# Moving the second query-key projection behind the guard transpose and the score matmuls in an attention and mixture-of-experts tower

## The chip, the cores and the metric

The kernel runs on one core of a Trainium2 chip. The metric is the device time of one execution in microseconds. The five engines are PE (TensorE), DVE (VectorE), ACT (ScalarE), POOL (GpSimd) and SP (SyncE); each works through its own list of instructions in order and meets the others at semaphores.

## The reference

Sixteen sequences of 128 tokens with 192 features pass through an embedding, an attention block with 12 heads of 16, and a switch mixture of experts with 16 experts, 64 places per sequence and expert.

```
h = layer_norm(sum of five table rows + two sin(tau * w + b) terms)
q, k, v = split(layernorm(h) @ qkv_w.T + qkv_b)
q, k = rms_norm(q), rms_norm(k)
out = softmax(q k^T / sqrt(16)) v
h = h + out @ proj_w.T + proj_b
normed = rms_norm(layernorm(h)); expert = argmax(normed @ w_router)
h = h + layernorm(h) + prob * (expert output, or normed where no place is left)
```

## The kernel before, in words

The work has an opening (table rows, sines), a stage of turns that does the embedding norm, the attention and the router for the 8 pairs of sequences, a planning part, and a last stage of 20 tiles of expert work. The change touches the stage of turns only.

In the turns four pairs are in flight. `turns` calls `pe_turn(t)`, `act_turn(t)`, `dve_turn(t)` and `pool_turn(t)` for t = 0 to 11, and each of these is an order written out by hand for its engine. A pair i has two sequences, u = 0 and 1. "Turn t" below is a turn of PE, and it is marked by the start of gs(t-2,1), its score matmuls for the guard.

The steps that matter, with their lines:

- `qk(i,u)` (L1290, matmuls at L1276 and L1277) projects queries and keys of one sequence into PSUM bank `psum_q[u]`.
- `squared(i,u)` on ACT (L594) squares them, `sqr(i,u)` on DVE (L921) sums the squares by head, `hn(i)` (L928 to L942, eight short instructions) makes the inverse roots for both sequences at once, and `mu(i,u)` (L949) scales and writes `qk_pad`.
- `tq` and `tk` on PE (L1317, L1309) transpose the scaled queries and keys; ACT copies them (L613, L606).
- `gs(i,u)` on PE (L1333) computes all scores into `psum_s`, three banks that both sequences use in turn. `gd(i,u)` on DVE (L957) takes the maximum of each row (the guard), `tg` on PE (L1339) transposes it, `guard_in` on ACT (L618) copies it negated, `sT` on PE (L1347) computes the scores again, transposed, and `sub` (L1356) adds the negated guard. `exp_scores` on ACT (L623) takes the exponentials; only then may the next `gs` write `psum_s`.
- `at` (L1373), `tp` (L1381), `to` (L1270, L1271) and `pr` on PE, with `pv_in` and `oT_in` on ACT and `od` on DVE (L966, L968), carry the attention to its projection. `vv` projects the values.
- `tn`, `lg` on PE and `cm`, `exp_logits` (L652, ACT), `cc` (L1020, L1022) and `un` (L1029, both DVE) are the router and the plain output of a pair one turn older; `first_of`, `place` and `slot` give the tokens their places, three times in the run: batch 0 between PE's turn 6 and DVE's turn 7, batches 1 and 2 in PE's turns 9 and 10.
- `plain_rows`, `word_rows`, `es`, `ed`, `st2` on DVE belong to the embedding of a later pair. They end with pair 7, so from DVE's turn 8 on there are none.
- `keep(bank, n)` on PE (L1414) issues n matmuls whose results nobody reads.

On PE turn t runs: to(t-3,1), pr(t-3,0), pr(t-3,1), tg(t-2,0), sT(t-2,0), sub(t-2,0), tx(t-1), tn(t-3,0), tn(t-3,1), keep, gs(t-2,1), lg(t-3,0), lg(t-3,1), qk(t-1,0), qk(t-1,1), tg(t-2,1), sT(t-2,1), sub(t-2,1), at(t-2,0), vv(t-1), at(t-2,1), tp(t-2,0), tq(t-1,0), tk(t-1,0), tp(t-2,1), to(t-2,0), gs(t-1,0), tk(t-1,1), tq(t-1,1). On DVE the stretch that answers to it runs: sqr(0), place, sqr(1), hn, mu(0), cc, un, mu(1), od(0), slot, rows and norm of the embedding, od(1), gd(0), and then rs, norm 3, gd(1), cm, first_of.

## Time and profile before

| | |
|---|---|
| median of 3 runs | 358.66 us (356.64, 358.66, 366.63) |
| the profiled execution | 356.64 us |
| its span | 354.9 us |
| busy: PE, PEld (weight loads), DVE, ACT, POOL | 307.8, 197.6, 273.1, 194.9, 182.4 us |
| mean granted TensorE clock | 0.948 of full speed |

Busy time is the time in which an engine executes an instruction. The span reaches from the first to the last instruction of the profiled execution; the execution itself is 1.7 us longer. A timeline row gives start, duration, engine, line, operation, the tile written and the tiles read, a count where consecutive instructions are merged, and in brackets how long the engine sat idle before it and what released it.

### The profile page before, as it was taken

How to read it: one execution, taken by the hardware profiler on the slowest of the kernel's cores; microseconds unless marked ns; L12 is line 12 of the kernel's file. 1: busy time of each engine (PE TensorE's matmuls, PEld its weight loads, DVE VectorE, ACT ScalarE, POOL GpSimd, SP SyncE). 2: the span in 40 equal slices, each digit the busy share in tenths (PEclk: the TensorE clock that was granted, in tenths of full speed). 3: DMA queues.
4: the chain of work that ended last, by engine and by line, in shares of the span. 5: the costliest groups of instructions: out<-in, count | busy, mean ns of one | idle time of the engine just before them, and what ended most of it. 6: DMA issues, size and time to landing. Idle time of an engine off the chain costs nothing.

```text
span 354.9 us, 10052 instructions
## 1 busy us (share of the span) xinstructions
PE 307.8 (87%) x3798; PEld 197.6 (56%) x3798; DVE 273.1 (77%) x758; ACT 194.9 (55%) x328; POOL 182.4 (51%) x179
## 2 busy tenths in 40 slices
PE   8996999799899999599999753693999999999960
PEld 3533567668678776477777521242465555555540
DVE  7687997858989897997767766852789889888930
ACT  1644555527575756257665422263477777777730
POOL 5777672787686840046101164713356756766421
PEclk9997899969999999999999995998799999999996
DMA  3435940326649680562424292295112112112100
GB/s 75 120 99 145 301 128 25 75 51 116 164 79 268 141 209 2 149 186 75 132 69 134 79 259 64 79 281 163 36 35 63 54 50 69 46 52 69 46 11 0
DMA packets 34497, 37.26 MB, mean 105 GB/s; under 512 B 5784, under 2 KB 32190, under 8 KB 34447
## 3 DMA queue, kind: packets, MB, share of 16 engines
q1 hardware_dynamic: 25680, 24.20, 24.0%
q0 software_dynamic: 8192, 11.84, 14.9%
q8 instruction: 30, 0.49, 0.6%
q10 hardware_dynamic: 576, 0.59, 0.6%
q14 instruction: 19, 0.15, 0.1%
HBM read 30.18 MB, written 6.82 MB: 104 GB/s over the span
## 4 chain that ended last, share of the span: by engine, by line
PE 61%; DVE 18%; issue 6%; DMA 4%; ACT 2%; SPq 2%; POOL 2%; DVEq 2%; POOLq 0%; ACTq 0%
PE psum L1545 11%; PE psum L1276 8%; PE psum L1523 7%; PE psum L1277 7%; PE psum L1333 5%; PE psum L1528 4%; PE psum L1347 3%; PE psum L1535 3%; PE psum L1414 3%; DMA weights<-in_wo 2%; POOL weights L406 2%; PE psum L1373 2%; DVE small L876 2%; DMA weights<-pair_rows,ids 1%; PE psum L1270 1%
## 5 line engine op out<-in xcount | busy, mean ns | idle before, releaser
L1219 DVE COPY shared<-weights 128x1152 f32 x120 | 85.3, 766 | 25.7 <-issue 12.0
L748 ACT COPY shared<-weights 128x1152 f32 x40 | 46.1, 1155 | 14.6 <-DVE blk_col L1210 9.0
L537 POOL DMA_INDIRECT tower_out<-shared,oidx x20 | 26.0, 1298 | 46.9 <-DVE shared L1233 43.2
L1545 PE MATMUL psum<-shared 128*32 128x192 f32 x960 | 43.6, 330 | 2.2 <-DVE shared L1233 2.1
L1545 PEld LDWEIGHTS psum<-shared 128*32 128x32 f32 x960 | 30.2, 111 | 21.0 <-issue 14.9
L1523 PE MATMUL psum<-shared 128*32 128x384 f32 x320 | 31.2, 510 | 6.7 <-DVE shared L1219 6.2
L1276 PE MATMUL psum<-shared,weights 96*128 96x192 f32 (+1 forms) x96 | 33.7, 434 | 0.0
L957 DVE TENSOR_REDUCE guard<-psum 128x12 bf16<-128x1536 f32 x16 | 28.1, 1755 | 4.1 <-PE psum L1333 4.1
L1277 PE MATMUL psum<-shared,weights 97*128 97x192 f32 (+1 forms) x96 | 30.7, 401 | 0.0
L445 POOL TENSOR_TENSOR small<-small,mhalf 128x2 f32<-128x2 f32 x16 | 13.1, 821 | 28.9 <-DVE small L884 28.8
L464 POOL TENSOR_TENSOR small<-small,mhalf 128x4 f32<-128x4 f32 x8 | 8.7, 1085 | 35.6 <-DVE small L996 35.6
L623 ACT ACTIVATE shared<-psum 128x1536 f32<-128x1536 f32 x16 | 23.2, 1450 | 4.9 <-PE psum L1356 4.8
L522 POOL DMA_INDIRECT blk_token<-expert_lists,blk_entry x20 | 21.5, 1073 | 7.4 <-issue 5.8
L530 POOL DMA_INDIRECT shared<-token_rows,blk_token x20 | 21.3, 1067 | 7.2 <-issue 5.5
L726 ACT ACTIVATE shared<-psum 128x768 f32<-128x768 f32 x20 | 16.2, 812 | 15.8 <-PE psum L1528 15.8
L472 POOL DMA_INDIRECT expert_lists<-tokens,slot_i x16 | 15.8, 987 | 17.6 <-DVE slot_i L1082 13.6
L1414 PE MATMUL psum<-shared 128*128 128x512 bf16 x82 | 22.4, 400 | 0.0
L1277 PEld LDWEIGHTS psum<-shared,weights 97*128 97x128 f32 x96 | 18.6, 203 | 5.6 <-issue 2.4
L1333 PE MATMUL psum<-weights 32*128 32x128 f32 x384 | 19.2, 288 | 2.1 <-ACT weights L606 2.0
L1276 PEld LDWEIGHTS psum<-shared,weights 96*128 96x128 f32 x96 | 16.8, 204 | 6.6 <-issue 4.1
L1333 PEld LDWEIGHTS psum<-weights 32*128 32x128 f32 x384 | 16.2, 191 | 7.6 <-issue 4.2
L730 ACT COPY shared<-psum 128x768 f32<-128x768 f32 x20 | 16.1, 803 | 6.8 <-PE psum L1535 6.8
(199 smaller groups left out, 675.7 us busy)
## 6 DMA issues: line engine op xcount, KB each, us to landing
weights<-in_wo SPq DMA_DIRECT2D x16, 576.0 KB, 6.7
weights<-in_wi SPq DMA_DIRECT2D x32, 192.0 KB, 4.5
weights<-in_wi SPq DMA_DIRECT2D x32, 96.0 KB, 4.8
token_rows<-shared SPq DMA_DIRECT2D x14, 192.5 KB
tower_out<-shared SPq DMA_DIRECT2D x14, 96.0 KB
token_rows<-shared ACTq DMA_DIRECT2D x2, 192.5 KB, 3.6
blk_token<-expert_lists,blk_entry POOLq DMA_INDIRECT x20
shared<-token_rows,blk_token POOLq DMA_INDIRECT x20, 3.2
```

The costliest lines, as they stand in the source:

```text
L522: G.indirect_dma_start(out=blk_token[:, q:q + 1], out_offset=None, in_=lists, in_offset=bass.IndirectOffsetOnAxis(ap=blk_entry[:, q:q + 1] ...
L537: G.indirect_dma_start(out=out, out_offset=bass.IndirectOffsetOnAxis(ap=oidx[q % 2][:, :], axis=0), in_=res[q % 2], in_offset=None, bounds ...
L623: S.activation(probsT[u], psum_s.rearrange("p b c -> p (b c)"), ACT.Exp).then_inc(sem(f"probs{u}"), 1)
L748: S.copy(w_now[NB - 1][:, lo:hi], weights[:, bass.ds(last_at[q % 2] + lo, hi - lo)]).then_inc(sem(("wi_last", "wo_last")[part]), 1)
L957: V.tensor_reduce(guard16[u][:, :].rearrange("p (g c) -> p g c", c=HPAD)[:, :, 0:CHUNKS], psum_s.rearrange("p g (c m) -> p g c m", m=P), A ...
L1219: V.tensor_copy(w_now[k][:, lo:hi], weights[:, bass.ds(at[q % 3][k] + lo, hi - lo)]).then_inc(sem(("wi_now", "wo_now")[part]), 1)
L1276: T.matmul(dst, xt[0:HALF, 0:P], w[0:HALF, 0, start:start + width], start=True, stop=False)
L1277: return T.matmul(dst, xt[0:k1, P:2 * P], w[0:k1, 1, start:start + width], start=False, stop=True)
L1333: last = T.matmul(psum_s[:, g, c * P:(c + 1) * P], qT[u][rows_, c * P:(c + 1) * P], kT[u][rows_, c * P:(c + 1) * P], start=True, stop=True)
L1414: T.matmul(bank, warm16[:, 0:P], warm16[:, :], start=True, stop=True)
L1523: T.matmul(hid_ps[k * BT:(k + 1) * BT, b, :], gT[:, b * P + k * BT:b * P + (k + 1) * BT], w_now[k][:, b * WI2:(b + 1) * WI2], start=True, ...
L1545: last = T.matmul(psum[q % 2][k * BT:(k + 1) * BT, 3, 0:D], hidT[:, c * P + k * BT:c * P + (k + 1) * BT], w_now[k][:, WI_COLS + c * D:WI_C ...
```

## The change

For u = 1 the transposed guard goes into the bank `psum_q[1]` where it went into `psum_t`, both where PE writes it and where ACT reads it. Therefore qk(t-1,1), which writes the same bank, is placed behind it, and waits for the copy of the guard (`guardT1`) as qk(t-1,0) waits for `guardT0`. It now stands behind sT(t-2,1) and ahead of sub(t-2,1). In the turns 6, 9 and 10 `place` stands ahead of it and of sub; in turns 9 and 10 it stood behind sub. In turn 2 four `keep` matmuls are added ahead of tg(0,1). On ACT squared(t-1,1) moves from ahead of guard_in(t-2,1) to behind exp_logits(t-3,0) and exp_logits(t-3,1). On DVE cc(t-4) moves from behind mu(t-2,0) to ahead of sqr(t-2,1).

```diff
--- before.py
+++ after.py
@@ -615,7 +615,7 @@
             def guard_in(i, u):
                 act.wait_ge(sem(f"p_guardT{u}"), i + 1)
                 freed(act, sem(f"p_sT{u}"), i)
-                S.activation(guardT[u][:, :], (psum_q[0], psum_t)[u][0:GW, 0:P], ACT.Copy, scale=-1.0).then_inc(sem(f"guardT{u}"), 1)
+                S.activation(guardT[u][:, :], psum_q[u][0:GW, 0:P], ACT.Copy, scale=-1.0).then_inc(sem(f"guardT{u}"), 1)
 
             def exp_scores(i, u):
                 act.wait_ge(sem(f"p_sT{u}"), i + 1)
@@ -680,12 +680,13 @@
                     rounded(6)
                 if live(t - 1):
                     squared(t - 1, 0)
-                    squared(t - 1, 1)
                 if live(t - 2):
                     guard_in(t - 2, 1)
                 if live(t - 3):
                     exp_logits(t - 3, 0)
                     exp_logits(t - 3, 1)
+                if live(t - 1):
+                    squared(t - 1, 1)
                 if t == 1:
                     sines(6)
                     rounded(7)
@@ -1090,12 +1091,12 @@
                     sh2(t - 1)
                 if t - 4 in (3, 6, 7):
                     place(batch_of(2 * (t - 4)))
+                if live(t - 4):
+                    cc(t - 4)
                 if live(t - 2):
                     sqr(t - 2, 1)
                     hn(t - 2)
                     mu(t - 2, 0)
-                if live(t - 4):
-                    cc(t - 4)
                 if live(t - 4):
                     un(t - 4)
                 if live(t - 2):
@@ -1292,8 +1293,7 @@
                 if i == 0:
                     pe.wait_ge(sem("linear"), 6)
                     pe.wait_ge(sem("const"), 16 * N_CONST)
-                if u == 0:
-                    freed(pe, sem("guardT0"), i)
+                freed(pe, sem(f"guardT{u}"), i)
                 over_d(psum_q[u][:, 0:2 * D], xT[u], wqkv, 0, 2 * D, True).then_inc(sem(f"p_qk{u}"), 1)
 
             def vv(i):
@@ -1336,7 +1336,7 @@
 
             def tg(i, u):
                 pe.wait_ge(sem(f"guard{u}"), i + 1)
-                T.matmul((psum_q[0], psum_t)[u][0:GW, 0:P], guard16[u][:, :], identb[:, 2, :], start=True, stop=True).then_inc(sem(f"p_guardT{u}"), 1)
+                T.matmul(psum_q[u][0:GW, 0:P], guard16[u][:, :], identb[:, 2, :], start=True, stop=True).then_inc(sem(f"p_guardT{u}"), 1)
 
             def sT(i, u):
 
@@ -1458,19 +1458,17 @@
                     lg(t - 3, 1)
                 if live(t - 1):
                     qk(t - 1, 0)
-                    qk(t - 1, 1)
-                if t == 9:
+                if t in (2, 9):
                     keep(psum_q[1], 4)
                 if live(t - 2):
                     tg(t - 2, 1)
                     sT(t - 2, 1)
-                if t - 3 == 3:
-                    place(0)
+                if t - 3 in (3, 6, 7):
+                    place(batch_of(2 * (t - 3)))
+                if live(t - 1):
+                    qk(t - 1, 1)
                 if live(t - 2):
                     sub(t - 2, 1)
-                if t - 3 in (6, 7):
-                    place(batch_of(2 * (t - 3)))
-                if live(t - 2):
                     at(t - 2, 0)
                 if live(t - 1):
                     vv(t - 1)
```

## Rows read from the trace of the kernel before

**Rows 1.** Busy time by stretch (windows), turns 3, 5 and 6.

```profile
core 0: us, PE busy (x) PEld busy (x) DVE busy (x) ACT busy (x) POOL busy (x), PEclk, DMA share, GB/s
...
71.50:94.90 23.40, 22.19 (x244) 16.76 (x243) 18.60 (x61) 11.21 (x25) 17.50 (x15) 0.85 0.55 123
...
113.20:131.50 18.30, 18.05 (x241) 14.32 (x241) 16.32 (x56) 12.03 (x27) 11.98 (x10) 1.00 0.84 198
131.50:155.50 24.00, 20.00 (x248) 14.84 (x248) 21.18 (x77) 12.15 (x27) 2.64 (x4) 1.00 0.42 119
```

**Rows 2.** Timeline of turn 5: start us, duration us, engine, line, tiles, idle before.

```profile
113.17 1.17 PE L1333 MATMUL psum<-weights 32*128 32x128 f32 x24
...
114.42 1.76 DVE L957 TENSOR_REDUCE guard<-psum 128x12 bf16<-128x1536 f32 x1
...
116.56 0.81 PE L1276 MATMUL psum<-shared,weights 96*128 96x384 f32 x2
...
117.85 0.22 PE L1339 MATMUL psum<-identb,guard 128*96 128x128 bf16 x1
...
118.05 0.49 ACT L594 ACTIVATE weights<-psum 128x384 f32<-128x384 f32 x1 [0.80 <-PE psum L1277]
118.43 0.26 ACT L618 ACTIVATE guardT<-psum 96x128 bf16<-96x128 f32 x1
118.57 0.58 DVE L921 TENSOR_REDUCE ms_qk<-weights 128x24 f32<-128x408 f32 x1 [0.65 <-ACT weights L594]
...
118.99 0.40 PE L1356 MATMUL psum<-guardT,identb 4*128 4x128 bf16 x12
...
121.18 0.56 DVE L949 TENSOR_TENSOR weights<-psum,rs_qk 128x384 f32<-128x384 f32 x1
...
121.66 0.16 DVE L1020 RECIPROCAL small<-small 128x2 f32<-128x2 f32 x1
...
122.05 0.75 DVE L1029 SCALAR_TENSOR_TENSOR shared<-shared 128x192 f32<-128x192 f32 x2
...
122.79 0.60 PE L1317 MATMUL psum<-ident,weights 128*96 128x128 f32 x4
...
123.18 0.22 DVE L966 RECIPROCAL small<-psum 128x12 f32<-128x12 f32 x1
...
124.02 0.27 PE L1270 MATMUL psum<-ident,shared 128*96 128x128 f32 x1
...
124.64 1.17 PE L1333 MATMUL psum<-weights 32*128 32x128 f32 x24 [0.23 <-ACT weights L606]
...
125.90 0.23 DVE L966 RECIPROCAL small<-psum 128x12 f32<-128x12 f32 x1
...
126.43 1.75 DVE L957 TENSOR_REDUCE guard<-psum 128x12 bf16<-128x1536 f32 x1
...
128.25 0.24 PE L1339 MATMUL psum<-identb,guard 128*96 128x128 bf16 x1
```

**Rows 3.** Timeline of VectorE, turn 2.

```profile
51.77 1.76 DVE L957 TENSOR_REDUCE guard<-psum 128x12 bf16<-128x1536 f32 x1 [0.28 <-PE psum L1333]
...
55.05 0.58 DVE L921 TENSOR_REDUCE ms_qk<-weights 128x24 f32<-128x408 f32 x1 [0.71 <-ACT weights L594]
...
62.57 1.76 DVE L957 TENSOR_REDUCE guard<-psum 128x12 bf16<-128x1536 f32 x1 [1.11 <-PE psum L1333]
```

**Rows 4.** Chain of waits, in order of time, turn 9: start us, us, what.

```profile
194.13 0.87 PE psum L1414 x4
```

**Rows 5.** Timeline of VectorE, turn 3.

```profile
76.21 1.76 DVE L957 TENSOR_REDUCE guard<-psum 128x12 bf16<-128x1536 f32 x1
```

**Rows 6.** Timeline of TensorE, turn 3.

```profile
77.59 1.40 PE L1276 MATMUL psum<-shared,weights 96*128 96x384 f32 x2
```

**Rows 7.** Timeline of turn 6, with the first batch of places.

```profile
138.12 0.29 DVE L1062 TENSOR_SCALAR shared<-psum 128x128 f32<-128x128 f32 x1 [1.27 <-PE psum L1409]
```

**Rows 8.** Timeline of turn 7.

```profile
168.15 1.76 DVE L957 TENSOR_REDUCE guard<-psum 128x12 bf16<-128x1536 f32 x1 [1.01 <-PE psum L1333]
```

## The prediction, made before the changed kernel was built

> **What bounds the kernel now.** I read the busy time by stretch first, then the timeline of one regular turn, then the idle times of DVE in the irregular ones. The change touches the turns alone, so the last stage of expert tiles, which starts after them, can only be shifted. A regular turn takes 18.3 us; PE is busy for 18.05 us of it and DVE for 16.32 us [rows 1]. From that row alone PE is the bound and DVE has 2 us to spare. The timeline says where the 2 us are. DVE waits 0.65 us for squared(1) before sqr(1) at 118.57, and from there on every instruction follows the one before it until the guard maximum at 126.43 [rows 2]. That maximum could have started about 1.25 us after its score matmuls (114.42 against 113.17 in the same turn), so at 125.89, since gs(0) began at 124.64; it came 0.54 us later because DVE had not reached it. tg(0) then starts 0.07 us behind the end of the maximum (126.43 + 1.75 = 128.18, 128.25), and sT, sub, exp and the next gs follow [rows 2]. So in a regular turn the second half hangs on the DVE chain which begins where the second qk lets squared(1) go. PE's first half hides it only up to gs(0).
>
> The Trainium skill, "Perfetto Trace Analysis", section Identifying the Most-Contended Engine, says that matmul busy time is a poor measure of TensorE's headroom and that weight-load busy time is a better one, while for VectorE occupancy is a fair measure. By it PE stands at 14.32 of 18.30 and DVE, at 16.32, is the engine to look at; by the matmul row it would be PE. With DVE a delay of its chain costs 0.75 us in this turn, with PE at most the 0.14 us worked out below. The start at 126.43 bears the rule out.
>
> **What moves in a regular turn (4 and 5).** On PE the same matmuls run. qk(1) no longer covers the guard maximum: this ends at 114.42 + 1.76 = 116.18, and tg(1) now wants to start where qk(1) did, at 116.56, so it is still covered by 0.38 us. tg and sT take 118.99 - 117.85 = 1.14 us, and by that qk(1) ends later, at 118.99 and not 117.85. Its new wait, for the guard copy, is free: squared(0) ends its issue about 0.38 us after it starts (118.43 - 118.05), the copy follows it on ACT and takes 0.26 us, which makes it ready near 117.4, while qk(1) can start only at 116.56 + 1.14 = 117.70. Behind qk(1) in PE's queue stand sub, at and vv, and had the copy been late, exp(1) would have waited. sub starts at 118.99 as before. The guard copy was no bound before either: it ended at 118.69, 0.3 us before sub [rows 2]. So the bank that is won and the earlier copy buy nothing.
>
> What is lost is on the other side. squared(1) starts 1.14 us later, and so does sqr(1). hn works on both sequences at once, so mu(0) is late as well, although the first qk is not. cc, which stood between mu(0) and un, costs 122.05 - 121.66 = 0.39 us and now lies in DVE's wait for squared(1), since the exponentials that it needs come earlier on ACT; nothing hides behind it. From un on DVE is 1.14 - 0.39 = 0.75 us late. Going down the chain: mu(0) ends at 121.18 + 0.56 + 1.14 = 122.88, so tq(0) starts 0.14 us late (122.93 for 122.79, with 0.05 us to pass the semaphore). od(0) starts at 123.93 and takes about 0.53 us (as od(1), 125.90 to 126.43), so to(0), at 124.02 before, starts near 124.55, and gs(0) 0.3 us late, near 124.94 (between 0.2 and 0.35). The guard maximum would be ready then, but DVE reaches it at 126.43 + 0.75 = 127.18. tg(0) and all that follows is 0.75 us late [rows 2]. Two turns give +1.5 us. The bounds are 0.28 (only tq late, twice) and 2.3 us (nothing of cc hidden, twice 1.14).
>
> **Turn 2.** There is no router work yet, so PE meets the guard maximum earlier. It ends at 51.77 + 1.76 = 53.53. Four keep matmuls take 0.87 us in the chain of turn 9 [rows 4]; they begin when qk(0) is issued, near 53.05, and end near 53.9, 0.35 us after the maximum. I take the whole step as 0.87 + 1.14 = 2.0 us on qk(1). DVE waited 0.71 us for squared(1) at 55.05 already, and cc is not alive, so nothing is given back. After it DVE ran on to od(0), PE waited for od(0) before gs(0), and the next maximum waited 1.11 us for that gs at 62.57 [rows 3]. So the whole 2.0 us passes. Bounds: 1.1 (the keeps inside the wait for the maximum) and 2.1.
>
> **Turn 3.** The granted clock is 0.85 of full speed over the turn, so part of it runs at 1.2 GHz in place of 2.4 [rows 1]. DVE's maximum ends late, at 76.21 + 1.76 = 77.97 [rows 5], and qk(0) is issued by 77.59 [rows 6]: here tg(1) waits 0.4 us, an idle time which qk(1) filled. With 0.4 more than in a regular turn and part of qk(1) at the higher clock where it was at the lower, qk(1) ends 1.0 to 1.4 us late; less 0.39 for cc that is 0.6 to 1.0. I take +0.9.
>
> **Turn 6.** This one gains. DVE waits 1.27 us for the place matmuls [rows 7], and those waited on PE for exp_logits, which stood behind squared(1) on ACT. exp_logits now goes ahead of it, and PE puts place ahead of qk(1). place comes 1.27 us earlier, the squares for sqr(1) are ready before DVE has finished place, and cc only changes its order within a chain without idle time. All of the 1.27 us is won, since DVE is the bound of this turn (21.18 of 24.0 us busy [rows 1]): -1.3. Bounds: 0 and -1.3.
>
> **Turns 7 to 10.** No embedding is left for DVE, and it waits 1.01 us before the maximum [rows 8], so only the late to(0) counts: 0.3 us in each of turns 7 and 8, +0.6. In turn 9 place goes ahead of sub, so sub, exp(1) and at(1) come up to 0.5 us later; DVE is busy with its own places meanwhile and od is reached a little late: +0.4, between 0 and 0.55. Turn 10 issues the same list.
>
> No DMA is issued or moved by PE, ACT or DVE here. SP's stores wait for un, which is 0.75 us late, and the loads of experts queue behind them; these transfers are not needed until the last stage. POOL's gathers are released by DVE's variances and shift with them.
>
> **Sum.** 2.0 + 0.9 + 1.5 - 1.3 + 0.6 + 0.4 = +4.1 us. The profiled execution took 356.64 us (span 354.9 and 1.7 around it), so 360.8 us, 1.2% more. It was the fastest of three; on their median of 358.66 the same sum would give 362.8. A change under about 2%, 7 us, is what a measurement of this kernel can hardly tell from none.
>
> **Rivals.**
> - Not slower: the DVE chain has slack that the timeline doesn't show, for instance a wait of PE's first half that absorbs it. Then the late squares cost nothing and only turn 6 acts, 356.6 - 1.3 = 355.4 us. For it: PE's busy 18.05 of 18.3 [rows 1]. Against: the maximum at 126.43 [rows 2]. It decides as soon as gd(0) starts less than 1.3 us after gs(0).
> - The clock: in turn 2 PE now waits some 2 us more before gs(0), and turn 3 already runs partly at half speed, 0.15 of 23.4 us lost, which is 7 us at 1.2 GHz [rows 1]. As long again would stretch about 4.5 us of matmul work to 9: 360.8 + 4.5 = 365.3 us. Against it: the four keeps are put in turn 2.
> - The guard maximum is not covered: its slack ahead of tg(1) falls from 1.67 us (117.85 - 116.18) to 0.38 [rows 2]. Were it late by 0.5 us more in five turns, 363.3 us.
> - Turn 2 is hidden, because POOL's row gathers and not DVE set the start of turn 3: 358.8 us. Against: POOL's inverse root waits for DVE's variance, which is late by the same 2 us.
>
> **How the numbers follow.** Forecast 0.48, not slower 0.18, clock 0.14, uncovered maximum 0.12, turn 2 hidden 0.08. The range reaches from 354.5, 0.9 below the first rival, to 367.5, the clock case with the 2.0 us between profiled execution and median. Against the median, faster by over 2% needs under 351.5, which no case reaches: 0.04. Slower by over 2% needs over 365.8: most of the clock case and a little of the next, 0.16. The rest, 0.80, is within 2%.
>
> **What would show it.** Right: in a regular turn L1297's second pair stands behind sT; sqr(1) comes 1.1 us later relative to gs(1); DVE waits over 1 us before it, with cc ahead of that wait; regular turns take 19.0 us; turn 2 is 2 us longer, turn 6 1.3 us shorter, and DVE's 1.27 us before L1062 is gone. Wrong: regular turns still of 18.3 us, idle time of PE before tg(1), or a mean clock in turn 3 that is not 0.85.

## The result, and the profile after

The changed kernel takes 370.38 us (median of 4, 367.86 to 371.43) against 358.00 us for the kernel before on the same chip (median of 4). The ratio is 1.030, with a 95% interval from 1.024 to 1.037: it is slower by 3%, where 1.2% was forecast, and the time lies above the range. The profiled execution has a span of 364.7 us, 366.4 us with the 1.7 around it; by it the change costs 9.8 us of span, where the sum had 4.1. In the further executions the kernel before took from 356.4 to 367.9 us, the longer ones with a lower mean clock. So each experiment below has its ratio to the kernel before of its own batch, in which executions over 1.5% above the fastest of their kernel are left out. What is left of the kernel before averages from 357.9 to 361.3 us in the four batches, so ratios of two batches can't be compared to better than about 1%, and the length of single turns in the traces says more.

The page of the changed kernel: busy time by engine, the granted clock in 40 slices, and the shares of the chain that ended last.

```profile
PE 317.1 (87%) x3788; PEld 200.4 (55%) x3802; DVE 273.7 (75%) x758; ACT 195.1 (54%) x328; POOL 183.6 (50%) x179
...
PEclk9996999965999999999999996799699999999996
...
PE 41%; DVE 30%; issue 9%; POOL 5%; DVEq 5%; DMA 3%; SPq 2%; ACT 1%; POOLq 0%
```

The clock row of the kernel before:

```profile
PEclk9997899969999999999999995998799999999996
```

VectorE's busy time has hardly moved (the kernel before had 273.1 us), since the change gives it no work. The chain runs through VectorE for 30% of the span. In the slices 9 and 10, where turn 3 lies, the clock row has 6 and 5, and before it had 6 and 9.

The busy time by stretch, turns 3 and 4, the columns as in [rows 1].

```profile
74.10:102.70 28.60, 26.94 (x243) 19.35 (x244) 18.72 (x61) 11.49 (x25) 17.41 (x15) 0.70 0.47 101
102.70:122.00 19.30, 18.75 (x240) 14.16 (x241) 16.35 (x56) 12.04 (x27) 14.01 (x12) 1.00 0.57 126
```

Turn 3 has become 28.6 us long from 23.4, and its mean clock fell from 0.85 to 0.70. A regular turn is 19.3 us instead of 18.3 and VectorE's busy time in it is the same 16.3 us. Turn 6 is 22.6 us instead of 24.0. The turns, each from its gs(1) to that of the next turn (the first L1333 of a turn), with the clock of turn 3, from the traces of each kernel:

```
kernel          turn 2   turn 3 (clock)    4      5      6      7      8
before          20.97    23.38  (0.85)   18.28  18.28  24.01  18.25  18.26
after           23.17    28.60  (0.70)   19.30  19.23  22.60  18.77  18.76
difference      +2.20    +5.22           +1.02  +0.95  -1.41  +0.52  +0.50
predicted       +2.0     +0.9            +0.75  +0.75  -1.3   +0.3   +0.3
a_nokeep        22.91    27.76  (0.82)   19.29  19.23  22.61  18.77  18.76
a_warm          23.17    29.00  (0.76)   19.30  19.21  22.62  18.77  18.77
a_turn2_early   22.05    27.87  (0.82)   19.29  19.23  22.61  18.77  18.77
b_warm          20.97    24.98  (0.86)   18.28  18.32  25.46  18.27  18.25
a_keep_tg       23.19    24.22  (1.00)   19.29  19.23  22.61  18.76  18.77
a_from4         22.05    24.94  (0.86)   19.30  19.22  22.61  18.77  18.76
a_cc_back       23.18    27.54  (0.81)   19.70  19.64  22.73  19.17  19.17
a_p3_first      23.18    26.96  (0.75)   19.22  19.23  22.60  18.77  18.76
b_p3_first      20.97    20.53  (1.00)   18.28  18.30  24.02  18.25  18.26
b_place_early   20.97    23.40  (0.85)   18.27  18.29  22.65  18.26  18.25
b_best          20.96    23.39  (0.85)   18.28  18.30  22.65  18.25  18.26
b_keep_tg       20.96    22.28  (1.00)   18.29  18.29  24.02  18.26  18.25
a_p3_keep       23.18    22.33  (1.00)   19.23  19.22  22.61  18.76  18.77
b_best_warm     20.97    21.12  (1.00)   18.28  18.29  22.66  18.26  18.25
```

From the start of turn 9 to the end another 0.4 us are added, which makes 9.4 of the 9.8 us; the rest lies ahead of turn 2. The other turns miss their terms by 0.1 to 0.3 us each. Turn 3 alone costs 4.3 us more than its term. (a_turn3_early is not in the table: its trace is of its longest execution, see batch 2. The 25.46 us of b_warm's turn 6 come with a fall of the clock to 0.50 from about 148 to 153 us, which the other traces do not have in that turn.)

The timeline of turn 4 of the changed kernel, which answers to [rows 2]; its gs(1) starts at 102.68, so 102.68 here stands against 113.17 there. (Between L683 and L1290 the lines stand one higher than before; in runs with inserted code they stand up to ten higher.)

```profile
102.68 1.17 PE L1333 MATMUL psum<-weights 32*128 32x128 f32 x24
...
103.91 1.76 DVE L958 TENSOR_REDUCE guard<-psum 128x12 bf16<-128x1536 f32 x1
...
106.07 0.22 PE L1339 MATMUL psum<-identb,guard 128*96 128x128 bf16 x1
...
107.31 0.91 PE L1277 MATMUL psum<-shared,weights 96*128 96x384 f32 x2
...
108.81 0.40 PE L1356 MATMUL psum<-guardT,identb 4*128 4x128 bf16 x12
108.91 0.49 ACT L594 ACTIVATE weights<-psum 128x384 f32<-128x384 f32 x1 [1.31 <-PE psum L1278]
...
109.43 0.58 DVE L922 TENSOR_REDUCE ms_qk<-weights 128x24 f32<-128x408 f32 x1 [1.36 <-ACT weights L594]
...
112.12 0.56 DVE L950 TENSOR_TENSOR weights<-psum,rs_qk 128x384 f32<-128x384 f32 x1
...
112.59 0.74 DVE L1030 SCALAR_TENSOR_TENSOR shared<-shared 128x192 f32<-128x192 f32 x2
...
114.38 0.31 PE L1271 MATMUL psum<-ident,shared 128*96 128x128 f32 x1 [0.25 <-DVE shared L969]
...
114.74 1.17 PE L1333 MATMUL psum<-weights 32*128 32x128 f32 x24
...
116.97 1.75 DVE L958 TENSOR_REDUCE guard<-psum 128x12 bf16<-128x1536 f32 x1
...
118.77 0.26 PE L1339 MATMUL psum<-identb,guard 128*96 128x128 bf16 x1
```

tg(1) starts 3.39 us after gs(1), where the second qk started before, and the second qk (107.31) follows sT. squared(1) starts 6.23 us after gs(1) where it was 4.88, and sqr(1) comes at 6.75 where it was 5.40, with an idle time of 1.36 us before it. So the squares are 1.35 us late, and by the time un starts 1.03 us of it is left (9.91 where it was 8.88). The guard maximum of the other sequence starts at 14.29 where it was 13.26, tg(0) follows it 0.05 us after its end, and with that the turn is 1.0 us longer. The step list of the prediction is there, link by link, and the links from the squares on come 0.2 to 0.3 us later than I had them: gs(0) is 0.59 us late (12.06 for 11.47), which is outside the 0.2 to 0.35 that I gave it.

VectorE in turn 2, which answers to [rows 3].

```profile
57.63 0.58 DVE L922 TENSOR_REDUCE ms_qk<-weights 128x24 f32<-128x408 f32 x1 [2.93 <-ACT weights L594]
```

It waits 2.93 us for the second squares where it waited 0.71, and 2.2 us come through to the end of the turn. In turn 6 the wait of 1.27 us of [rows 7] is gone.

Turn 3, the start of it, in which the loss is. First the timeline, PE and VectorE.

```profile
72.97 0.32 PE L1271 MATMUL psum<-ident,shared 128*96 128x128 f32 x1 [1.84 <-DVE shared L989]
...
74.08 1.45 PE L1333 MATMUL psum<-weights 32*128 32x128 f32 x24
...
78.52 0.17 DVE L1002 SCALAR_TENSOR_TENSOR small<-small 128x2 f32<-128x2 f32 x1 [1.86 <-POOL small L464]
...
78.80 1.76 DVE L958 TENSOR_REDUCE guard<-psum 128x12 bf16<-128x1536 f32 x1
...
80.61 0.34 PE L1339 MATMUL psum<-identb,guard 128*96 128x128 bf16 x1 [0.52 <-DVE guard L958]
...
80.88 2.09 PE L1347 MATMUL psum<-weights 32*128 32x128 f32 x24
...
82.90 1.65 PE L1277 MATMUL psum<-shared,weights 96*128 96x384 f32 x2
...
85.76 0.61 PE L1356 MATMUL psum<-guardT,identb 4*128 4x128 bf16 x12
...
86.38 0.58 DVE L922 TENSOR_REDUCE ms_qk<-weights 128x24 f32<-128x408 f32 x1 [3.87 <-ACT weights L594]
```

PE had been idle for 1.84 us at 72.97, as in the kernel before, and during gs(1) at 74.08 the clock falls: 24 score matmuls take 1.45 us there and 2.09 in sT (80.88), where they take 1.17 in turn 4. VectorE waits 1.86 us for POOL at 78.52, so the guard maximum ends near 80.56 and PE waits for it. Only behind that, and behind sT, comes the second qk, from 82.90 to 85.76: 2.86 us in place of the 1.50 of turn 4. VectorE waits 3.87 us for the squares (86.38). Next the same stretch in slices of 5 us.

```profile
70.00:75.00 5.00, 3.16 (x34) 2.01 (x35) 3.46 (x15) 2.65 (x5) 3.89 (x6) 0.98 0.27 74
75.00:80.00 5.00, 5.00 (x21) 3.11 (x17) 3.04 (x10) 0.98 (x2) 4.51 (x5) 0.50 0.20 45
80.00:85.00 5.00, 4.48 (x30) 3.12 (x29) 2.06 (x10) 1.54 (x6) 4.08 (x3) 0.50 0.32 43
85.00:90.00 5.00, 5.00 (x45) 3.60 (x44) 3.23 (x12) 3.30 (x5) 4.39 (x3) 0.50 0.48 59
90.00:95.00 5.00, 4.78 (x62) 3.60 (x63) 2.82 (x8) 2.22 (x5) 0.25 (x1) 0.81 0.85 219
```

The clock is at its lower level (1.2 GHz) from about 75 to about 92 us. PE was busy for nearly all of that time, 5.00 us of 5 in two of the slices. In the kernel before the half-clock stretch of this turn went from about 72 to 78.8, so it too began in gs(1) and was over before tg(1).

### The profile page after: what moved, and what is told of

Its sections match the earlier page's. It is cut to its first block, busy times and chain, and to the rows that moved or that the text cites. A ratio compares the mean times of both kernels' runs of the same rounds, so it can differ in the third digit from the quotient of the medians.

```text
span 364.7 us, 10053 instructions
## 1 busy us (share of the span) xinstructions
PE 317.1 (87%) x3788; PEld 200.4 (55%) x3802; DVE 273.7 (75%) x758; ACT 195.1 (54%) x328; POOL 183.6 (50%) x179
## 4 chain that ended last, share of the span: by engine, by line
PE 41%; DVE 30%; issue 9%; POOL 5%; DVEq 5%; DMA 3%; SPq 2%; ACT 1%; POOLq 0%
PE psum L1543 7%; PE psum L1277 6%; DVE shared L1220 6%; PE psum L1278 5%; PE psum L1521 4%; DVEq L1224 4%; PE psum L1347 4%; PE psum L1333 3%; PE psum L1526 2%; POOL shared L406 2%; DMA weights<-in_wo 2%; POOL weights L406 2%; DVE small L877 2%; PE psum L1414 2%; PE psum L1533 2%
## 5 line engine op out<-in xcount | busy, mean ns | idle before, releaser
L1277 PE MATMUL psum<-shared,weights 96*128 96x192 f32 (+1 forms) x96 | 35.0, 448 | 0.0
L1278 PE MATMUL psum<-shared,weights 97*128 97x192 f32 (+1 forms) x96 | 31.7, 413 | 0.0
L464 POOL TENSOR_TENSOR small<-small,mhalf 128x4 f32<-128x4 f32 x8 | 8.7, 1087 | 37.8 <-DVE small L997 37.8
L530 POOL DMA_INDIRECT shared<-token_rows,blk_token x20 | 22.1, 1105 | 8.9 <-issue 4.6
L727 ACT ACTIVATE shared<-psum 128x768 f32<-128x768 f32 x20 | 16.3, 813 | 16.0 <-PE psum L1526 16.0
L594 ACT ACTIVATE weights<-psum 128x384 f32<-128x384 f32 x16 | 7.8, 490 | 26.7 <-PE psum L1278 26.7
L922 DVE TENSOR_REDUCE ms_qk<-weights 128x24 f32<-128x408 f32 x16 | 9.2, 577 | 15.8 <-ACT weights L594 15.8
L1333 PE MATMUL psum<-weights 32*128 32x128 f32 x384 | 19.0, 285 | 1.4 <-ACT weights L606 1.0
L1419 PE MATMUL psum<-time_w,weights 4*128 4x385 f32 x32 | 19.9, 802 | 0.0
```

Of the source, the lines that this page charges most:

```text
L530: G.indirect_dma_start(out=grow[q % 4], out_offset=None, in_=rows, in_offset=bass.IndirectOffsetOnAxis(ap=blk_token[:, q:q + 1], axis=0),) ...
L1277: T.matmul(dst, xt[0:HALF, 0:P], w[0:HALF, 0, start:start + width], start=True, stop=False)
L1278: return T.matmul(dst, xt[0:k1, P:2 * P], w[0:k1, 1, start:start + width], start=False, stop=True)
L1333: last = T.matmul(psum_s[:, g, c * P:(c + 1) * P], qT[u][rows_, c * P:(c + 1) * P], kT[u][rows_, c * P:(c + 1) * P], start=True, stop=True)
```

## The experiments

Names that begin with a_ start from the changed kernel, names with b_ from the kernel before. Four batches were run. "Keeps" are matmuls whose result nobody reads.

### Batch 1: is turn 3 lost by the idle time of turn 2?

a_nokeep takes the four keeps out of turn 2.

```diff
-                if t in (2, 9):
+                if t == 9:
                     keep(psum_q[1], 4)
```

> The changed kernel without the four keep matmuls in turn 2. Theory A (the DVE chain behind the late second qk costs about 1 us a turn, and turn 3 loses another 4 us because TensorE runs at 1.2 GHz for 17 us of it): turn 2 is 0.5 to 0.9 us shorter than the 23.2 us of the changed kernel, turn 3 stays near 28.6 us with a granted clock near 0.70; total within 1 us of the changed kernel. Rival B (the four keeps are what shifts the clock, by moving the work against it): turn 3 falls back towards 24.5 us with a clock near 0.85, total about 5 us less. Rival C (the length of turn 3 is set by POOL's gathers, not by the clock): turn 3 stays 28.6 us at any clock.

Measured: 367.7 us, ratio 1.019 (1.012 to 1.026). Turn 2 is 0.26 us shorter, so most of the keeps lay in the wait for the maximum, and turn 3 is 27.76 at a clock of 0.82. Here the clock holds through gs(1) and falls behind a wait of PE for the maximum of 2.98 us, ahead of tg(1), so this is another course of the clock than in the changed kernel's own trace.

a_warm and b_warm fill the 1.84 us of idle time ahead of tn(0) in turn 3 with eight keeps, in the changed kernel and in the one before.

```diff
                 if live(t - 3):
+                    if t == 3:
+                        keep(psum_q[0], 8)
                     tn(t - 3, 0)
```

> The changed kernel with eight more keep matmuls in turn 3 ahead of tn(0,0), in the 1.84 us for which PE waited for L989 on DVE. Theory A: the clock doesn't fall at 74.5 us or falls for a shorter time, and turn 3 goes from 28.6 us to 24 to 25 us; the total is 4 us less than the changed kernel and about 5 us over the one before. Rival C (POOL's gathers set turn 3): the clock is near 1.00 and turn 3 still takes over 27.5 us. If the clock falls all the same, the cause lies earlier, in the idle time of turn 2.

> The kernel before with eight keep matmuls in turn 3 ahead of tn(0,0), in the 1.84 us for which PE waited. Theory A: turn 3 of the kernel before is bound by DVE's guard maximum, which comes late whatever the clock, so a clock that stays up gives it back at most 0.5 to 1.5 us: total 355 to 358 against 357 to 358. If the clock cost what its 3.5 us of lost speed says, the total would be 3 us less.

Measured: a_warm 369.29 us, 1.020 (1.012 to 1.029); b_warm 361.25 us, 1.0005 (0.997 to 1.004). Neither has a shorter turn 3, against the 24 to 25 us expected of a_warm (29.00), and b_warm is no faster than the kernel before. The timeline of TensorE says why. First a_warm, turn 3, gs(1), tg(1) and sT(1):

```profile
75.18 1.17 PE L1333 MATMUL psum<-weights 32*128 32x128 f32 x24
...
81.70 0.34 PE L1339 MATMUL psum<-identb,guard 128*96 128x128 bf16 x1 [2.97 <-DVE guard L958]
81.98 2.09 PE L1347 MATMUL psum<-weights 32*128 32x128 f32 x24
```

And the same three of b_warm:

```profile
71.61 1.17 PE L1333 MATMUL psum<-weights 32*128 32x128 f32 x24
...
78.13 0.26 PE L1339 MATMUL psum<-identb,guard 128*96 128x128 bf16 x1 [1.68 <-DVE guard L957]
78.32 1.65 PE L1347 MATMUL psum<-weights 32*128 32x128 f32 x24
```

The clock is up through gs(1) (1.17 us in both), and with that the first part of the turn is done sooner. (That the keeps did it isn't shown: in a_nokeep, and in a_turn2_early below, gs(1) takes 1.17 us without them.) But the guard maximum, which waits for POOL, ends at the same time as ever, and PE now waits for it: 2.97 us in the changed kernel, 1.68 us in the one before, where the second qk still stands ahead of tg(1). Behind that wait the clock falls, sT takes 2.09 and 1.65 us, and the fall now hits work that nothing hides.

a_turn2_early puts the second qk and the old bank back in turn 2 alone, so that turn 2 has the order it had. (Here four keeps write over the second queries and keys of one pair of sequences, so its output is wrong. a_from4 below, whose keeps write elsewhere, has the same turn 2, 22.05 us.)

```diff
+def late(t): return t > 2
+def guard_bank(i, u): return psum_t if u == 1 and not late(i + 2) else psum_q[u]
...
                     qk(t - 1, 0)
+                    if not late(t):
+                        qk(t - 1, 1)
```

> The changed kernel, with the second qk of turn 2 alone back in its old place (and the guard of that turn back in psum_t); the four keeps stay. Theory A with the cause of the clock in turn 3's own order (the matmuls between gs(0,1) and the second qk don't bring the clock back): turn 2 is about 21.5 us, 1.5 us shorter, and turn 3 keeps 27 to 28.6 us and a clock near 0.70. Rival D (turn 2's later qk, and the idle time behind it, makes the clock fall for longer): turn 3 goes to about 24.3 us with a clock near 0.85, and the total is 5 to 6 us less.

Measured: 368.69 us, 1.021 (1.014 to 1.028). Turn 2 is 1.1 us shorter and turn 3 stays at 27.87 us. Its tg(1):

```profile
79.39 0.34 PE L1348 MATMUL psum<-identb,guard 128*96 128x128 bf16 x1 [2.98 <-DVE guard L966]
```

So turn 3 stays long without the later qk of turn 2, and my rival of the clock, as I had put it, falls.

### Batch 2: what in turn 3 itself?

a_turn3_early keeps the old order in turn 3 alone (late(t) is t != 3); a_from4 keeps it in turns 2 and 3 (t > 3).

> The changed kernel, with the second qk of turn 3 alone back in its old place (guard of that turn in psum_t). Theory E (in turn 3 the guard maximum comes late, because DVE waits for POOL ahead of it; the second qk was what PE did meanwhile; without it PE idles up to 3 us or stays at 1.2 GHz through sparse matmuls): turn 3 falls from 28 to 29 us to 24 to 25 us, its clock is 0.85 or more, and the other turns don't move (turn 2 23.2, turns 4 and 5 19.2). Rival D (turn 2's idle time is the cause): turn 3 stays over 27 us.

> The changed kernel with the old order and bank in turns 2 and 3, the new ones from turn 4 on (the four keep matmuls of turn 2 write psum_t). Theory A: turns 4 and 5 take 19.2 us (1.0 more than before), turn 6 22.6 (1.4 less), turns 7 and 8 18.8 (0.5 more), as in the changed kernel, and turns 2 and 3 are as before (21 to 22 and 23.4 to 25 us); total 1.5 to 3 us over the kernel before at the same clock. Rival: a loss that comes from somewhere else (opening, last stage) would keep the total over 365.

Measured: a_turn3_early 364.35 us, 1.017 (1.010 to 1.024); a_from4 362.0 us, 1.012 (1.004 to 1.019), with turn 3 back at 24.94 us (clock 0.86). By the ratio that is about 4 us over the kernel before, where 1.5 to 3 had been expected. Its tg(1):

```profile
80.01 0.26 PE L1348 MATMUL psum<-identb,guard 128*96 128x128 bf16 x1 [1.68 <-DVE guard L966]
```

a_from4 and a_turn2_early differ in the order of turn 3 (and in the bank into which the keeps of turn 2 write), and in both traces gs(1) runs at full clock and the clock falls behind the wait ahead of tg(1). So this is a fair pair: the new order costs turn 3 27.87 - 24.94 = 2.93 us there. b_warm (24.98) with the old order and a_nokeep (27.76), a_warm (29.00) and a_cc_back (27.54) with the new one have the same course of the clock and bear it out.

The trace of a_turn3_early, of its execution of 368.94 us, has the other course: the clock is at half when gs(1) begins and stays there for some 17 us of the turn, although the second qk covers the maximum and PE doesn't wait ahead of tg(1). With the old order in it, turn 3 took 27.83 us at a clock of 0.70, where 24 to 25 at 0.85 or more had been expected. So the old order doesn't keep the clock up by itself.

a_keep_tg leaves the new order and fills both idle times of turn 3: a_warm and twelve keeps ahead of tg(1).

```diff
+                if t == 3:
+                    keep(psum_q[1], 12)
                 if live(t - 2):
                     tg(t - 2, 1)
```

> The changed kernel with eight keep matmuls ahead of tn(0,0) and twelve ahead of tg(1,1), both in turn 3: about 1.7 and 2.6 us at 2.4 GHz, in the time for which PE would wait. Theory E: the clock stays up over turn 3, PE's wait ahead of tg(1,1) shrinks from 3 us to under 0.5 us, turn 3 takes 24.5 to 25.5 us, and the total is 3 to 4 us less than the changed kernel. If the order itself costs those 4 us whatever the clock, turn 3 stays over 27 us with a clock near 1.00.

Measured: 365.44 us (365.18 to 365.61), 1.021 (1.016 to 1.026). Twelve matmuls that compute nothing take turn 3 from 29.00 us (a_warm) to 24.22. This is the best evidence that in a_warm the clock was lost through PE's idle time ahead of tg(1), since the two differ in nothing else. (The ratios, 1.020 and 1.021, don't show it; they belong to two batches.) Its window for turn 3, clock 1.00:

```profile
75.60:99.80 24.20, 22.18 (x254) 15.53 (x253) 18.60 (x60) 11.29 (x25) 17.35 (x15) 1.00 0.54 119
```

And the timeline behind its guard maximum:

```profile
82.14 0.26 PE L1339 MATMUL psum<-identb,guard 128*96 128x128 bf16 x1 [0.38 <-DVE guard L958]
...
83.42 0.91 PE L1277 MATMUL psum<-shared,weights 96*128 96x384 f32 x2
...
84.91 0.40 PE L1356 MATMUL psum<-guardT,identb 4*128 4x128 bf16 x12
...
85.54 0.58 DVE L922 TENSOR_REDUCE ms_qk<-weights 128x24 f32<-128x408 f32 x1 [1.50 <-ACT weights L594]
```

a_cc_back puts cc behind mu(0) again.

```diff
-                if live(t - 4):
-                    cc(t - 4)
                 if live(t - 2):
                     sqr(t - 2, 1)
                     hn(t - 2)
                     mu(t - 2, 0)
+                if live(t - 4):
+                    cc(t - 4)
```

> The changed kernel with cc back behind mu(0) on DVE. The prediction's account (cc hides in DVE's wait for the late squares and gives back 0.39 us in turns that DVE binds): turns 4 and 5 are 0.3 to 0.4 us longer (19.6), turns 7 and 8 up to 0.2, turn 6 the same within 0.1. If cc were not on the chain: nothing moves.

Measured: 368.88 us, 1.032 (1.026 to 1.038). VectorE in turn 4:

```profile
109.78 0.58 DVE L922 TENSOR_REDUCE ms_qk<-weights 128x24 f32<-128x408 f32 x1 [2.00 <-ACT weights L594]
...
112.93 0.16 DVE L1021 RECIPROCAL small<-small 128x2 f32<-128x2 f32 x1
...
113.32 0.75 DVE L1030 SCALAR_TENSOR_TENSOR shared<-shared 128x192 f32<-128x192 f32 x2
```

The wait for the squares is 2.00 us where it was 1.36, the two small instructions stand ahead of un again, and every regular turn is 0.40 us longer, turns 7 and 8 too. So cc's move hides 0.39 us a turn, as forecast. It does so in turns 7 and 8 as well, where I had expected up to 0.2. The reading of [rows 8] still stands, for in turn 7 of the changed kernel the maximum waits for gs(0) as before:

```profile
177.02 1.76 DVE L958 TENSOR_REDUCE guard<-psum 128x12 bf16<-128x1536 f32 x1 [1.10 <-PE psum L1333]
```

But cc stands ahead of od(0) on VectorE, and od(0) lets to(0) and so gs(0) go. The late to(0) carries all of it.

### Batch 3: POOL's part, and the useful half of the change

POOL raises the variances to the power -1/2 for the router (p3, L464) behind the row gathers that it issues for a later turn. a_p3_first and b_p3_first put p3 ahead of them in turn 3.

```diff
+                if t == 3:
+                    p3(t - 3)
                 if 3 <= t and live(t + 2):
                     gather_words(t + 2)
```

> The changed kernel with POOL's p3(0) of turn 3 put ahead of its two row gathers (gather_words), so that DVE gets the inverse root about 2 us earlier and the guard maximum of turn 3 starts earlier. Theory E: PE's wait ahead of tg(1,1) in turn 3, 3.0 us where the clock was up, falls to 1 us or less; turn 3 takes 23 to 25 us and the total is 4 to 6 us less than the changed kernel. If POOL is not what holds the maximum: turn 3 stays over 27 us.

> The kernel before with the same edit on POOL. The guard maximum of turn 3 starts up to 2 us earlier; PE's second qk no longer covers it alone. Turn 3 goes from 23.4 us to 21.5 to 22.5 us where the clock allows it: total 1 to 2 us less than before. If the half clock at the start of the turn is the bound there: nothing.

Measured: a_p3_first 365.98 us, 1.015 (1.006 to 1.023); b_p3_first 359.16 us, 0.991 (0.985 to 0.997). The timeline of b_p3_first, turn 3:

```profile
72.45 1.17 PE L1335 MATMUL psum<-weights 32*128 32x128 f32 x24
...
75.21 1.76 DVE L959 TENSOR_REDUCE guard<-psum 128x12 bf16<-128x1536 f32 x1
...
77.13 0.22 PE L1341 MATMUL psum<-identb,guard 128*96 128x128 bf16 x1
```

The guard maximum starts 2.76 us after gs(1), where it started 4.70 us after it before (76.21 - 71.51, [rows 5]), and tg(1) follows the second qk without a wait. In a_p3_first PE still waits 1.02 us ahead of tg(1), and its clock fell there (0.75): turn 3 takes 26.96 us, where 23 to 25 had been expected.

b_place_early takes from the change only what turn 6 gained by: the exponentials of the logits between the squares on ACT, and place ahead of tg(1) in turn 6, with the second qk where it was. b_best is that and p3 first.

```diff
                     squared(t - 1, 0)
-                    squared(t - 1, 1)
-                if live(t - 2):
-                    guard_in(t - 2, 1)
                 if live(t - 3):
                     exp_logits(t - 3, 0)
                     exp_logits(t - 3, 1)
+                if live(t - 1):
+                    squared(t - 1, 1)
+                if live(t - 2):
+                    guard_in(t - 2, 1)
...
+                if t - 3 == 3:
+                    place(0)
                 if live(t - 2):
                     tg(t - 2, 1)
                     sT(t - 2, 1)
-                if t - 3 == 3:
-                    place(0)
```

> The kernel before with one part of the change alone: on ACT exp_logits ahead of squared(t-1,1) (there it fills a wait of 0.8 us), guard_in behind, and on PE place(0) of turn 6 ahead of tg. The prediction's account of turn 6 (DVE's 1.27 us of waiting for place comes from exp_logits' place on ACT): turn 6 goes from 24.0 to 22.7 us, all other turns stay within 0.1 us, total 1.3 us less than before. If the gain of turn 6 came from another part of the change: 24.0 us.

> Both edits of the kernel before together: exp_logits between the squares with place(0) early, and p3(0) first on POOL. If they add, 2.5 to 3.5 us less than before, turn 3 near 22 us, turn 6 near 22.7 us; by the spread of the clock the interval may still reach 1.

Measured: b_place_early 360.97 us, 0.998 (0.993 to 1.003); b_best 357.67 us, 0.989 (0.982 to 0.996). Turn 6 takes 22.65 us in both, 1.36 less, and the regular turns stay at 18.3: the gain of turn 6 doesn't need the late second qk. In the profile of b_best turn 3 takes 23.39 us at a clock of 0.85 (22 expected), in that of b_p3_first 20.53 us at 1.00. TensorE has the same order in it in both, and idles 1.84 and 1.85 us ahead of tn(0); only ACT's order differs. So that idle time alone doesn't decide whether the clock falls in gs(1).

### Batch 4: how much of turn 3 is the clock?

Until here the only turn 3 of the changed kernel at full clock (24.22 us) had been set against one of the kernel before at 0.85 (23.38), which gives +0.84 and seems to bear my +0.9 out. b_keep_tg gives the fair partner: the kernel before with eight keeps ahead of tn(0) and eight ahead of tg(1) in turn 3.

> The kernel before, turn 3 only: eight keep matmuls ahead of tn(0) and eight ahead of tg(1), so that PE has no long idle time there. It asks what turn 3 of the kernel before takes with the clock up all through, against which a_keep_tg's 24.22 us has to be read. Theory X (the late second qk costs turn 3 much more than in a regular turn, because DVE's guard maximum comes last there and everything behind tg(1) is uncovered): gs(1) to tg(1) 6.5 us as in b_warm, tg(1) to the next gs(1) 15.4 us as in the kernel before, so 21.9 us, and 2.3 us of the 5.2 are the late qk, the rest the clock. Rival Y (my +0.9 of the prediction holds at an even clock): 23.4 us, clock 1.00. If the clock falls all the same: 24 to 25 us, and the question stays open. Time of the whole: X 1.5 us less than before, ratio 0.996; Y 1.00.

Measured: 357.57 us, 0.9945 (0.991 to 0.998), and the 12 executions lie between 356.56 and 358.38 us, while the 23 of the kernel before beside them lie between 356.37 and 367.90 (the 10 that the ratio uses up to 361.36). Its window for turn 3:

```profile
72.60:94.90 22.30, 20.97 (x250) 15.27 (x250) 18.50 (x60) 11.30 (x25) 17.78 (x16) 1.00 0.58 129
```

And its timeline behind the guard maximum:

```profile
79.17 0.26 PE L1339 MATMUL psum<-identb,guard 128*96 128x128 bf16 x1
...
80.24 0.57 DVE L921 TENSOR_REDUCE ms_qk<-weights 128x24 f32<-128x408 f32 x1
...
80.36 0.40 PE L1356 MATMUL psum<-guardT,identb 4*128 4x128 bf16 x12
```

Turn 3 of the kernel before takes 22.28 us at full clock. tg(1) starts 6.5 us after gs(1) in both kernels (79.17 - 72.64; 82.14 - 75.62), as it is POOL and VectorE that set it. From there sub (L1356) starts 1.19 us later in the kernel before and 2.77 us later in the changed one, with the second qk between, and the squares for sqr(1), which were ready, are waited for (80.24 against 85.54, 1.07 and 3.40 us after tg). They are 2.33 us late, and cc gives 0.39 of it back. So the change costs 24.22 - 22.28 = 1.94 us in turn 3 at full clock. Rival Y of this experiment, my own +0.9, is refuted; what was expected by X, 21.9 us, was 0.4 short.

a_p3_keep takes both causes away in the changed kernel: p3 first, eight keeps ahead of tn(0), five ahead of tg(1).

> The changed kernel with POOL's p3 of turn 3 ahead of the row gathers, eight keep matmuls ahead of tn(0) and five ahead of tg(1) in turn 3. With p3 early the maximum starts as soon as the scores are there and PE waits 1.0 us for it (a_p3_first), which the keeps fill. If the clock is what is left of turn 3's loss: clock 1.00, tg(1) 4.6 us after gs(1), turn 3 about 22.3 us in place of 28.6, and the whole about 6 us faster than the changed kernel, ratio 1.010 to 1.015 against before. If the clock falls anyway: 26 to 27 us and no better than a_p3_first (1.015).

Measured: 363.16 us, 1.010 (1.005 to 1.014). Turn 3 takes 22.33 us at full clock, 6.3 less than in the changed kernel, as expected. Against b_p3_first (20.53 at full clock) the late second qk still costs 1.80 us, though p3 is early in both. tg(1) starts 4.57 us after gs(1) in a_p3_keep and 4.68 in b_p3_first: the maximum ends hardly before the second qk would, so tg(1) has almost nothing to gain and the second qk comes behind it all the same.

b_best_warm is b_best with the eight keeps ahead of tn(0).

> b_best (the kernel before with exp_logits between the squares, place ahead of tg in turn 6, p3 first in turn 3) with eight keep matmuls ahead of tn(0) in turn 3, where PE idles 1.84 us. In b_best's profile the clock fell there for some 7 us and turn 3 took 23.4 us, in b_p3_first's it did not and the turn took 20.5. If the idle time is what brings the fall: clock 1.00 and 20.5 us in the profile, fewer of the long times among the executions, ratio 0.985 or a little under. If the keeps are no help: turn 3 at 0.85 and the ratio of b_best, 0.989.

Measured: 355.12 us (353.59 to 357.70), 0.989 (0.982 to 0.995). Its window for turn 3:

```profile
71.90:93.00 21.10, 19.14 (x245) 14.49 (x244) 18.53 (x61) 11.12 (x24) 17.16 (x15) 1.00 0.60 135
```

The clock is at 1.00 in turn 3, and none of its 6 executions takes longer than 357.7 us. With about 1% it beats both kernels, as b_best and b_p3_first do. Its ratio is that of b_best, so what the keeps bring to it beyond that can't be told from these runs. Turn 3 takes 21.12 us, where 20.5 had been expected. The other 0.6 us are the price of ACT's new order once p3 is early, for the guard copy stands behind the second squares there, and sub waits for it:

```profile
78.45 0.40 PE L1359 MATMUL psum<-guardT,identb 4*128 4x128 bf16 x12 [0.60 <-ACT guardT L620]
```

The new order with the old bank for the guard copy was not tried alone.

## Why the prediction was wrong

**What held.** The main reason held: VectorE's chain from the second squares decides a regular turn, and TensorE's matmul row does not. By the Trainium skill, "Perfetto Trace Analysis", section Identifying the Most-Contended Engine, VectorE was the engine to look at; the trace agrees, with 1.35 us on the squares and 1.0 us on the turn, where the matmul row would have allowed 0.14. a_cc_back shows cc's 0.39 us, and b_place_early shows turn 6's gain (1.36 us, 1.3 forecast) by itself. Turn 9 held too, as far as the 0.4 us from its start to the end of the span show. Turn 2 held in its sum alone (2.2 for 2.0): by a_nokeep the keeps are 0.26 of it, not 0.87, since they lie in the wait for the maximum, and the late second qk is 22.91 - 20.97 = 1.94, not 1.14, as tg(1) has to wait for the maximum first. With the old order the keeps come behind the second qk and are no longer hidden, which is why a_turn2_early gets only 1.1 us back.

**Small terms, too small.** The regular turns cost 1.0 and not 0.75, turns 7 and 8 0.5 and not 0.3. I let the second qk take as long as before. Behind sT its first two matmuls take 0.91 us (107.31), where they took 0.81 behind the first qk (116.56 in [rows 2]), and it starts 1.24 and not 1.14 us behind tg. So the squares were 1.35 us late and not 1.14. In turns 7 and 8 it is the same lateness, through od(0), to(0) and gs(0). Together these made 0.9 us of the difference.

**The step that failed: turn 3.** I wrote "here tg(1) waits 0.4 us, an idle time which qk(1) filled", and took +0.9; it cost 5.22. The 0.4 us came from [rows 5, 6], where the maximum ends at 77.97 and the first qk has been issued at 77.59, and these rows lie in a stretch at half clock. PE was slow there, and so its work happened to reach nearly to the end of the maximum. In the changed kernel's own profile, at half clock again, the wait is 0.52 us; at full clock it is 2.97 (a_warm), and 1.68 even with the second qk ahead of tg(1) (b_warm). Two things follow, and I had neither.
- The second qk's whole time comes behind tg(1), onto the path, since tg(1) can't move ahead: the maximum is late there whatever PE does (it waits for POOL's p3, and even with p3 early tg(1) starts only 0.1 us sooner than behind the second qk). The squares are 2.33 us late at full clock, less 0.39 for cc that is 1.94 us (a_keep_tg against b_keep_tg), not 0.9.
- PE stands idle in the place where it had the second qk, and where the clock falls behind that wait, all that follows is on the path. In the pair with this course in both traces (a_turn2_early against a_from4) the order costs 2.93 us, 1.0 more than at full clock.

The rest of the 5.22, 2.3 us, is clock as well, but it is the difference of one execution of each kernel: against the kernels at full clock the half clock costs 28.60 - 24.22 = 4.38 us in the changed kernel's trace, where it lasts 17 us, and 23.38 - 22.28 = 1.10 in the one before, where it lasts 7. That the new order makes it last longer when it begins in gs(1) isn't shown, and a_turn3_early, with 27.83 us at 0.70 in the old order, speaks against counting on it.

Of the 5.7 us by which the difference of the spans missed the sum (9.8 for 4.1), turn 3 is 4.3, the other turns together are 1.0, and 0.4 lies ahead of turn 2. The clock is not needed for the sum to be short: with turn 3 at full clock in both (a_keep_tg and b_keep_tg) the turns 2 to 8 differ by 146.07 - 140.35 = 5.7 us, where the sum had 3.7. The median lies 4 us above the profiled execution: the four executions behind it ran at a lower clock still (0.90 to 0.91 against 0.94); no trace shows where.

**The rivals.** The clock rival (0.14) had the right cause in kind, but named turn 2's idle time as its source, which a_turn2_early refutes; its price of 4.5 us, for about 7 us more at half clock, stands against the 3.28 that the clock cost more in this pair of traces, for some 10 us more. The uncovered guard maximum (0.12) is what happens in turn 3, at four times the 0.5 us a turn that I gave it. In the regular turns it stayed covered. I judged it by the slack of a regular turn, 1.67 us, while in turn 3 the maximum was already the last to come. In turn 3 these two rivals meet in one wait, which becomes path and can lose the clock, and as two cases with separate prices they could not reach 370 us. The range was too narrow on that side: it added neither of them to the forecast's other terms at full size.

**What stays open.** That PE's idle time ahead of tg(1) brings the loss of clock is shown by a_keep_tg, in which only keeps differ from a_warm. In the changed kernel's own profile, though, the clock was already at half 5 us before that wait, and PE's idle time at the wait was 0.52 us; why it stayed at half through two slices of full PE is not explained by these runs. Nor is it why the clock falls in gs(1) in some traces (the kernel before, b_place_early, b_best, the changed kernel) and not in others with about the same idle time ahead of it (b_p3_first, a_from4, a_nokeep). How much of the measured 3% is the clock therefore stays open: the medians of a_keep_tg and b_keep_tg, from two batches, are still 7.9 us apart (365.44 and 357.57), 5.7 of it in the turns 2 to 8 of their traces and the rest ahead of and behind them.

## What to carry to other kernels

Read slack only in a stretch whose clock is the one the changed kernel will have: a wait of 0.4 us beside matmuls at 1.2 GHz was one of 3.0 us at 2.4. Before moving work away from in front of a wait, look at each turn that differs from the regular one and ask what ends that wait; where another engine does, as in turn 3 here, the moved work lands on the path and leaves a hole in which TensorE can lose its clock. A reordering that mixes a gain with a loss is worth taking apart: here the part that gained (place and the exponentials early, then p3 early) did not need the part that lost.

## What the hardware showed that I had not expected

- The granted clock stayed at 1.2 GHz for some 17 us in turn 3 while TensorE's busy share in slices of 5 us was 0.9 to 1.0. It fell behind idle times of 1.68 us (b_warm), 1.84 us (changed kernel) and 2.97 us (a_warm), and did not fall behind one of 1.85 us in b_p3_first. The Trainium skill, "TensorE: Matmul & The Clock Gate", section A second HAM failure mode: psum-queue depth-cycling, tells of a kernel whose TensorE often idles briefly between groups of matmuls and whose clock goes back and forth between its two levels. The traces here agree in that idle times of this length were followed by a fall; within turn 3 they show one fall and one rise each.
- In the kernel before, sixteen keeps in turn 3 (3.8 us of matmuls, in time that PE had idle) went with a range of 356.6 to 358.4 us in 12 executions, where the 10 executions without them that the ratio uses went up to 361.4. That it is turn 3 in which the longer ones lose is likely, but no trace of one shows it.
- Two 96-row matmuls of the same shape took 0.81 us behind others of their kind (116.56 in [rows 2]), 0.91 behind the 32-row ones (107.31 in the changed kernel) and 1.65 behind those at half clock (82.90).
